# Image tower with experts: centre tap on ScalarE, accumulating scatter, regrouped up projection, last tap in three pieces

### What is the reference?

```python
x = gelu(bn(conv(x, w0)))                       # 3 -> 12 channels, 3x3
y = gelu(bn(depthwise_conv3x3(regions(x))))     # 49 regions of 12x12, 12 channels each
x = gelu(regions_back(bn(grouped_conv1x1(y)) + regions(x)))
x = conv(gelu(conv(gelu(conv(x, 4, stride=4)), 2, stride=2)), 2, stride=2)   # with bn: 25 tokens
h = concat(cls_tok, tokens)
h = h + causal_attention(layernorm(h))          # 12 heads of 16, rotary
x = layernorm(h)
x = x + attention(layernorm(x))
xn2 = layernorm(x)
logits = xn2 @ w_gate                           # 8 experts
gates, idx = softmax(top2(logits))
moe = sum(g[:, None] * (gelu(xn2 @ W1[e] + b1[e]) @ W2[e] + b2[e]) for the two chosen e)
return h + x + moe
```

### What does the change do?

The centre tap of the depthwise convolution becomes three ScalarE passes after the first Gelu; VectorE keeps the other eight, the last of them in three instructions with a signal each, for which the three pieces of the second Gelu wait one by one. In the expert loop the up projection does its six full-height matmuls first and its six half-height ones after, in the order of pairs 1, 2, 0, in six banks that are used for every tile; the turned rows share two of these banks. The gates are computed in the router, per part, and travel with each row of `sorted_x`; a tile's results are multiplied by them and scattered with addition onto `sums`, which holds a copy of `H` from the beginning of the loop. The reading back and the combination on VectorE go, and the output is copied from `sums`, DRAM to DRAM.

```diff
+UPS = (1, 2, 0)
+TAPS = [(dy, dx) for dy in (-1, 0, 1) for dx in (-1, 0, 1) if dy or dx]
@@ PSUM banks of the expert loop
-            return ps[:, 2 * ((v + c // 2) % 2) + c % 2, 0:ET]
+            return ps[:, c, 0:ET]
         def turned(h):
-            return ps[:, 4, h * ET:(h + 1) * ET]
+            return ps[:, h, ET:2 * ET]
@@ sync
             load_rows(0, 0)
+            sp.dma_start(sums[ROWS:].rearrange("(a p) e -> p a e", p=128), filler[:, :, 0:E]).then_inc(sums_set, 16)
+            sp.dma_start(sums[0:ROWS].rearrange("(b t) e -> b t e", t=NTOK), H[:]).then_inc(sums_set, 16)
             load_rows(0, 1)
...
-            for c, (s, m) in enumerate(CMB):
-                sp.dma_start(Y[:, s:s + m], by_token[:, s:s + m]).then_inc(y_back[c], 16)
-            for c, (s, m) in enumerate(CMB):
-                sp.wait_ge(combined, c + 1)
-                sp.dma_start(out[:, s:s + m, :], H[:, s:s + m, :]).then_inc(stored, 16)
+            part = ROWS // OUTS
+            for c in range(OUTS):
+                sp.dma_start(out.rearrange("b t e -> (b t) e")[c * part:(c + 1) * part], sums[c * part:(c + 1) * part]
+                             ).then_inc(stored, 16)
@@ gpsimd, scatter
-                    pool.indirect_dma_start(results[:], bass.IndirectOffsetOnAxis(ap=dest[v % 4][:, a:a + 1], axis=0),
-                                            yt[v % 2][:, a, :], None).then_inc(y_out, 16)
+                    pool.indirect_dma_start(sums[:], bass.IndirectOffsetOnAxis(ap=dest[v % 4][:, a, 0:1], axis=0),
+                                            yt[v % 2][:, a, :], None, compute_op=ALU.add).then_inc(y_out, 16)
@@ tensor, turn_rows
+                if v or not isinstance(i, int):
+                    pe.wait_ge(gelu_done, 3 * t)
@@ tensor, up
-                for p in range(3):
-                    pe.wait_ge(gelu_done, 3 * t + p + 2)
+                pe.wait_ge(gelu_done, 3 * t + 3)
+                for p in UPS:
+                    if p == 0 and inside(i, v + 1):
+                        pe.wait_ge(xf_done, t + 3)
                     for c in (2 * p, 2 * p + 1):
-                        pe.matmul(up_bank(v, c), w1s[u][:, 128 * c:128 * c + 128], xf[u][:, 0, :], start=True, stop=False)
+                        pe.matmul(up_bank(c), w1s[u][:, 128 * c:128 * c + 128], xf[u][:, 0, :], start=True, stop=False)
+                for p in UPS:
                     for c in (2 * p, 2 * p + 1):
                         rows = slice(64 * (c % 2), 64 * (c % 2) + 64)
-                        last = pe.matmul(up_bank(v, c), w1s[u][rows, ...], xf[u][rows, 1, :], start=False, stop=True)
+                        last = pe.matmul(up_bank(c), w1s[u][rows, ...], xf[u][rows, 1, :], start=False, stop=True)
                     last.then_inc(up_mm, 1)
@@ scalar, convolution: end of gelu0, and gelu_dw
+                for j in range(3):
+                    y = slice(4 * j, 4 * j + 4)
+                    act.wait_ge(gelu0_done, 3 * n + j + 1)
+                    act.activation(acc[u][:, y], g0[u][:, y], ACT.Identity, scale=wdw[:, k % NGRP, 4:5]
+                                   ).then_inc(center_done, 1)
-                act.wait_ge(dw_done, n + 1)
                 for j in range(3):
                     y = slice(4 * j, 4 * j + 4)
+                    act.wait_ge(dw_done, 3 * n + j + 1)
@@ scalar, act_step: out_of_turn(i, v + 1) now ahead of all three gelu(i, v, p)
@@ vector, depthwise
-                dve.wait_ge(gelu0_done, 3 * (n + 1))
-                dve.wait_ge(pw_done, 3 * (n - 1) + 6)
-                for t, (tap, dy, dx) in enumerate(RECTS):
+                dve.wait_ge(center_done, 3 * (n + 1))
+                for t, (dy, dx) in enumerate(TAPS):
...
-                    if t == 0:
-                        ins = dve.tensor_scalar(o, src, w, None, ALU.mult)
+                    if t:
+                        dve.wait_ge(dwtap, 7 * n + t)
+                    if t < 7:
+                        dve.scalar_tensor_tensor(o, src, w, o, ALU.mult, ALU.add).then_inc(dwtap, 1)
+                        continue
+                    for j in range(3):
+                        rows = slice(4 * j, min(4 * j + 4, RH - 1))
+                        dve.scalar_tensor_tensor(o[:, rows], src[:, rows], w, o[:, rows], ALU.mult, ALU.add
+                                                 ).then_inc(dw_done, 1)
@@ vector, router, per part, before the ranks
+                link(dve.tensor_tensor(gg[:, 0, part], top[:, part, 1], top[:, part, 0], ALU.subtract))
+                dve.sem_inc(e_ready, 1)
+                dve.wait_ge(e_exp, k + 1)
+                link(dve.tensor_scalar(gg[:, 0, part], gg[:, 1, part], 1.0, None, ALU.add))
+                link(dve.reciprocal(g12[:, 0, part], gg[:, 0, part]))
+                link(dve.tensor_tensor(g12[:, 1, part], gg[:, 1, part], g12[:, 0, part], ALU.mult))
+                link(dve.tensor_copy(XS[:, part, E + 1:E + 2], g12[:, 0, part].unsqueeze(2)))
@@ vector, y_copy
+                dve.wait_ge(y_steps, 2 * t + 2 + 2)
+                for a in range(2):
+                    last = dve.tensor_scalar(yt[u][:, a], yt[u][:, a], dest[v % 4].bitcast(F32)[:, a, 1:2], None, ALU.mult)
+                last.then_inc(y_ready, 1)
@@ vector, end
-            for c, (s, m) in enumerate(CMB):
-                dve.wait_ge(y_back[c], 16)
-                for j in range(TOPK):
-                    for t in range(s, s + m):
-                        last = dve.scalar_tensor_tensor(H[:, t, :], Y[:, t, j, :], g12[:, j, t:t + 1], H[:, t, :],
-                                                        ALU.mult, ALU.add)
-                    link(last)
-                dve.sem_inc(combined, 1)
```

More of the change, by code:

```diff
@@ L78 @@
 DBANK = 6
+UPS = (1, 2, 0)
 PARTS = ((0, 12), (12, 14))
-CMB = [(0, 7), (7, 7), (14, 6), (20, 6)]
+ROWS = NIMG * NTOK
+OUTS = 4
 def bc(ap, dim, n):
@@ L114, in lane @@
     return 64 * (r // RH2) + C1 * (r % RH2)
-RECTS = [(4, 0, 0)] + [(3 * (dy + 1) + dx + 1, dy, dx) for dy in (-1, 0, 1) for dx in (-1, 0, 1) if dy or dx]
+TAPS = [(dy, dx) for dy in (-1, 0, 1) for dx in (-1, 0, 1) if dy or dx]
 ORDER1 = (0, 2, 1, 3)
@@ L229, in vit_tower @@
         X = sb("X", [128, NTOK, E], to=att)
-        XS = sb("XS", [128, NTOK, E + 1], to=att)
+        XS = sb("XS", [128, NTOK, E + 2], to=att)
         N = XS[:, :, 0:E]
@@ L254, in vit_tower @@
         pos = sb("pos", [128, TOPK, NTOK], I32, to=att)
-        id2 = sb("id2", [128, NTOK], I32, to=att)
-        filler = sb("filler", [128, 2, E + 1], to=att)
+        filler = sb("filler", [128, 2, E + 2], to=att)
         full = sb("full", [128, NEXP, MAXT], to=att)
@@ L268, in vit_tower @@
         fill_r = sb("fill_r", [128, NEXP], I32)
-        back = ExitStack()
-        Y = sb("Y", [128, NTOK, TOPK, E], to=back)
-        back.close()
         W1 = sb("W1", [128, NEXP, 3 * HID // 2])
         W2 = sb("W2", [128, NEXP, HC * E])
-        xt = [sb(f"xt{u}", [128, 2, E + 1]) for u in range(2)]
-        dest = [sb(f"dest{v}", [128, 2], I32) for v in range(4)]
+        xt = [sb(f"xt{u}", [128, 2, E + 2]) for u in range(2)]
+        dest = [sb(f"dest{v}", [128, 2, 2], I32) for v in range(4)]
         xf = [sb(f"xf{u}", [128, 2, ET]) for u in range(2)]
@@ L287, in vit_tower, with up_bank @@
         all_values = nc.dram_tensor("all_values", (NIMG, NTOK, E), F32).ap()
-        sorted_x = nc.dram_tensor("sorted_x", (NEXP * ECAP, E + 1), F32).ap()
-        results = nc.dram_tensor("results", (SLOTS + 2 * 128, E), F32).ap()
+        sorted_x = nc.dram_tensor("sorted_x", (NEXP * ECAP, E + 2), F32).ap()
+        sums = nc.dram_tensor("sums", (ROWS + 2 * 128, E), F32).ap()
         ps = ctx.enter_context(nc.psum_tensor("ps", [128, 8, 512], F32))
-        def up_bank(v, c):
-            return ps[:, 2 * ((v + c // 2) % 2) + c % 2, 0:ET]
+        def up_bank(c):
+            return ps[:, c, 0:ET]
         def turned(h):
-            return ps[:, 4, h * ET:(h + 1) * ET]
+            return ps[:, h, ET:2 * ET]
         def rowsof(lane0, lanes, row, n):
@@ L316, in vit_tower @@
         gelu0_done = sem("gelu0_done")
+        center_done = sem("center_done")
         dw_done = sem("dw_done")
@@ L419, in vit_tower @@
         y_landed = sem("y_landed")
-        y_back = [sem(f"y_back{c}") for c in range(len(CMB))]
-        combined = sem("combined")
+        sums_set = sem("sums_set")
         stored = sem("stored")
@@ L542, in _ @@
             sp.wait_ge(y_out, 32 * TILES)
-            sp.wait_ge(up_mm, 3 * TILES)
-            by_token = results[0:SLOTS].rearrange("(b t j) e -> b t j e", b=NIMG, j=TOPK)
-            for c, (s, m) in enumerate(CMB):
-                sp.dma_start(Y[:, s:s + m], by_token[:, s:s + m]).then_inc(y_back[c], 16)
-            for c, (s, m) in enumerate(CMB):
-                sp.wait_ge(combined, c + 1)
-                sp.dma_start(out[:, s:s + m, :], H[:, s:s + m, :]).then_inc(stored, 16)
-            sp.wait_ge(stored, 16 * len(CMB))
+            part = ROWS // OUTS
```

(80 more changed lines are left out.)

### What does the profiler show before the change?

The page is one execution under the profiler, slowest core; times in us unless marked ns, Lnnn a source line. Parts: engine busy times, 40 slices in busy tenths (PEclk is TensorE's granted clock), DMA queues, the critical chain, the costliest instruction groups (busy, mean ns, idle before and its releaser), DMA issues.

```text
span 1879.1 us, 33460 instructions
## 1 busy us (share of the span) xinstructions
PE 1445.5 (77%) x11529; PEld 861.8 (46%) x11529; DVE 1460.2 (78%) x1819; ACT 793.3 (42%) x1636; POOL 675.8 (36%) x1031
## 2 busy tenths in 40 slices
PE   3777878777788887776688988588788049999992
PEld 1233333333333333334645557544468037777772
DVE  3999999999999999992589986557765326666675
ACT  0466566556566656653312221333322024444440
POOL 0222322322232232231368782089951722222221
PEclk9878988897897888887899986789966569999996
DMA  3333433443343343331132230153315211111114
GB/s 112 100 97 99 112 95 89 114 104 98 98 110 98 100 112 98 99 71 27 51 71 52 46 55 1 38 100 55 65 18 217 99 56 53 52 52 52 52 45 179
DMA packets 126709, 152.28 MB, mean 81 GB/s; under 512 B 20023, under 2 KB 109473, under 8 KB 126081
## 3 DMA queue, kind: packets, MB, share of 16 engines
q1 hardware_dynamic: 108385, 117.33, 23.1%
q0 software_dynamic: 18208, 33.39, 7.7%
HBM read 86.38 MB, written 20.88 MB: 57 GB/s over the span
## 4 chain that ended last, share of the span: by engine, by line
DVE 39%; PE 33%; POOL 13%; issue 8%; ACT 2%; DMA 2%; SPq 2%; DVEq 0%; POOLq 0%; ACTq 0%
DVE acc L1231 29%; POOL kbd L588 10%; PE ps L921 5%; PE ps L940 4%; PE ps L924 3%; POOL sorted_x L605 3%; DVE acc L1228 3%; PE ps L653 2%; PE ps L798 2%; PE ps L823 2%; PE ps L941 2%; PE ps L708 1%; PE ps L672 1%; PE ps L885 1%; PE ps L886 1%
## 5 line engine op out<-in xcount | busy, mean ns | idle before, releaser
L1231 DVE SCALAR_TENSOR_TENSOR acc<-g,wdw,acc 128x1936 f32<-128x1936 f32 (+1 forms) x320 | 744.6, 2327 | 11.3
L433 POOL DMA_DIRECT2D patches<-g x392 | 219.0, 592 | 644.8 <-ACT g L989 623.4
L588 POOL TENSOR_TENSOR kbd<-qkT,headmask 96x156 f32<-96x156 f32 x512 | 319.8, 660 | 159.1 <-ACTq L1068 91.4
L653 PE MATMUL ps<-xin,w 45*64 45x384 f32 x2880 | 251.9, 502 | 34.7 <-DMA xin<-in_windows_dram 30.6
L672 PE MATMUL ps<-acc,wpw 64*64 64x384 f32 x960 | 147.0, 686 | 169.7 <-ACT acc L974 150.0
L653 PEld LDWEIGHTS ps<-xin,w 45*64 45x64 f32 x2880 | 121.4, 138 | 159.5 <-issue 93.6
L974 ACT ACTIVATE acc<-acc,sbdw 128x768 f32<-128x768 f32 x120 | 103.5, 925 | 194.3 <-DVE acc L1231 184.9
L966 ACT ACTIVATE g<-ps,sb 128x768 f32<-128x768 f32 x120 | 119.0, 992 | 124.0 <-PE ps L653 123.9
L621 POOL DMA_INDIRECT results<-yt,dest x66 | 67.0, 1015 | 262.1 <-DVE yt L1447 244.1
L672 PEld LDWEIGHTS ps<-acc,wpw 64*64 64x64 f32 x960 | 49.2, 187 | 244.4 <-issue 240.4
L989 ACT ACTIVATE g<-ps,bpw 128x192 f32<-128x192 f32 x480 | 155.4, 440 | 12.2 <-PE ps L677 11.0
(11 more groups left out here) (142 smaller groups left out, 2175.6 us busy)
## 6 DMA issues: line engine op xcount, KB each, us to landing
xin<-in_windows_dram SPq DMA_DIRECT2D x160, 236.2 KB
patches<-g SPq DMA_DIRECT2D x392, 54.0 KB
patches<-g POOLq DMA_DIRECT2D x392, 54.0 KB, 2.7
vrep<-all_values SPq DMA_DIRECT2D x64, 312.0 KB
W<-in_W_dram SPq DMA_DIRECT2D x16, 576.0 KB, 11.2
xt<-sorted_x SPq DMA_DIRECT2D x33, 193.0 KB, 2.4
all_values<-XS SPq DMA_DIRECT2D x26, 192.0 KB, 2.0
b2e<-in_L_ffn_b_dram SPq DMA_DIRECT2D x33, 96.0 KB, 2.9
```

The lines of the kernel that those rows point to most:

```text
L433: eng.dma_start(patches[k % 2][:, h, r, :], g3[k % 2][row0:row0 + C1, r // RH2, :, :]).then_inc((q_loaded if h else p_loaded)[k % 2], 16)
L588: last = pool.tensor_tensor(kbd[sub % 2][:, h, j, :].rearrange("p (g k) -> p g k", g=6), bc(qkT[u][:, 2 + h, :, 4 * sub + j], 1, 6), bc(he ...
L653: last = pe.matmul(rowsof(64 * h, 64, 4 * j + 2 * side, 2), w0[rows, dx, :], xin[k % 2][rows, h, 2 * j:2 * j + 2, dx * BI:dx * BI + ROW], ...
L1231: ins = dve.scalar_tensor_tensor(o, src, w, o, ALU.mult, ALU.add)
```

### How long did it take before?

| | |
|---|---|
| median of 3 runs | 1878.73 us (1876.48 to 1889.78) |
| profiled execution | 1880.95 us, span 1879.1 us |
| granted TensorE clock, mean | 0.855 |
| TensorE busy | 1445.5 us (77%) |
| VectorE busy | 1460.2 us (78%) |
| ScalarE busy | 793.3 us (42%) |
| GpSimd busy | 675.8 us (36%) |
| second Gelu of a step, ScalarE, 128x768, mean | 925 ns, 120 times |
| depthwise taps of 128x1936 and 128x2112, VectorE, means | 2235 and 2419 ns, 160 times each |
| centre tap, VectorE, 128x2304, mean | 1416 ns, 40 times |

### What did the forecast say?

VectorE was taken to bound the convolution and TensorE the expert loop, with a further saving at the end. The terms -30 - 25 + 10 - 13 = -58 us gave 1820 us, range 1798 to 1846.

### Faster or slower?

Change in run time: -3.2%.

The changed kernel took 1822.11 us (median of 4 runs, 1810.46 to 1825.94) against 1877.61 us before (4 runs): a ratio of 0.9682, 95% interval 0.963 to 0.9734. The profiled execution took 1824.37 us, span 1822.5 us, mean granted clock 0.864.

A forecast was written before the change was run, and what follows sets the result against it.

The forecast's parts named there:

- Convolution: Depthwise convolution, VectorE setting the pace: centre tap's move saves 1.42 us a step, splitting the last adds 0.3; net about -30 us.
- the loop turns: In the convolution, where VectorE already waits 2.2 us: ScalarE's added passes were to lose 5 us at each of three.
- Expert loop: Up projection on TensorE: four fewer changes of matmul height at about 0.2 us, -0.8 us a tile, -25 us over 33.
- Start of the loop: Before the second tile's first projection in the expert loop: its load waits behind the 2.6 MB store of H, +8 us.
- routing: In the router, before the expert loop: computing the gates earlier was to add 2 us.
- End: After the expert loop: reload, combination and store, 27.3 us, become one DRAM copy of 12 to 15 us, -13 us.
- The slower outcome that was feared: Expert loop: accumulating scatter takes 14 us a tile, the loop waits 150 us more, ending near 1985 us; chance of slower 0.06.

### Why was the prediction right?

The forecast was 1820 us, and the kernel took 1822.11. The main cause is two engines' work per unit: VectorE's step of the convolution went from 20.23 to 19.03 us, forty times, and TensorE's tile of the expert loop from 9.50 to 8.71 us, 33 times; the shorter end, 13.7 us, is the third part. With the centre tap back on VectorE and the last tap whole the kernel took 1854.86 us, with the old order of the matmuls alone 1840.93 us.

- **Convolution, forecast -30 us (40 x 1.1 less 15 at the loop turns).** The mechanism holds; the step's gain was nearly right, the loss at the turns was put at more than twice its size. A step lost 1.20 us: 1.45 for the centre tap with its gap, less 0.25, of which the three pieces of the last tap are 0.18. At loop turns, where the loops of ten steps begin anew, 5 us were to be lost at each of three. After the first two steps VectorE waits 11.0 us for ScalarE in all against 4.5, so 6.5 and not 15 were given back, at two turns and, 1.6 us of it, at a place where TensorE's granted clock was 0.56. 48.0 - 6.5 is 41.5 of the 41.7 us that the stage lost, from which the first tap's later start takes 5.2 us. Of that 2.6 us is the centre pass ahead of it; the rest is as much as runs of this same convolution differ by, whose first tap came at 35.9, 37.5 and 38.6 us.
- **What the three pieces of the last tap are for was not priced.** They let the second Gelu begin sooner; the forecast counted only their cost. With the last tap whole a step is 18.85 us, but VectorE's waits from the first tap on grow by 7.2 us, 25.4 in place of 18.2, and the stage is the same, 773.7 us against 774.0.
- **Expert loop, forecast -25 us, TensorE still the limit.** Right: -23.4 us from the second to the last tile. With the old order in the new banks a tile takes 9.50 us again. Each of the four saved changes between full-height and half-height matmuls is 0.79 / 4 = 0.2 us. It is not the accumulating into a bank just written that costs it: four full-height instructions in a row, which open their banks, and four half-height ones, which add to them, each take 0.2 us longer than four from the middle of a longer row. On such changes, the Trainium skill's page "TensorEngine Tiling (Array Packing)", Tiling Modes under Key Properties, says that changing the tiling mode drains TensorE; by that rule the gap is paid at each change whatever lies on either side, and the trace agrees, with 0.2 us at each. VectorE, forecast at 8.2 us of a tile, was busy for 220.3 us of the 31 tiles' 270.3, or 7.1 us a tile, and kept clear of the limit by more than was thought.
- **Start of the loop, forecast +8 us; routing, +2 us.** Right in kind, and both too large. The second tile's load waited behind the store of H, but the tile's start was only 6.6 us later; with the load issued ahead of the store the first projection came 5.2 us sooner. The stretch that ends with the last routed row's issue took 131.4 us against 131.3, so no cost of the gates shows there.
- **End, forecast -13 us.** Right as a sum, -13.7: the copy takes 10.5 us where reading back, combining and storing took 27.3, and from the last projection to the landing of the last scatter it is 22.4 us instead of 19.3, since the accumulating scatters of the last three tiles queue up.
- **The slower outcome that was feared, a scatter of 14 us a tile, did not come.** A pair takes 1.55 + 0.30 + 1.55 us on GpSimd and lands 3.5 us after an issue: about 6.9 us, under the 8.71 of a tile. The sum for that case, near 1985 us, left out the 10 us that the forecast itself adds for the loop's start and the routing.
- **What the sum left out.** 10 us between the last tap and GpSimd's last masking of keys, late in the second attention, where the program is the same; 7.1 of them are TensorE's clock level in that one run, as the last section shows. They stood against a convolution that gained 6.5 us more than forecast and a loop start and routing that cost 3.3 us less; the misses nearly cancel, so the closeness of 1820 to 1822 is in part luck.

### What carries over to other kernels?

Price a move per unit of the engine that sets the pace, and then look for the places where that engine already waits, here the loop turns: a pass added on the feeding engine was free in the steady state here and was paid there. Matmuls of unlike height were cheaper in two runs than in alternation, 0.2 us a change, if the PSUM banks can be held open, and single banks were enough while the rest of the pipeline covered the wait. A large store queued ahead of a small load that the next stage needs delays that stage once, by 5.2 us here, and moving one line gives it back.

### What did the runs show of the hardware?

The convolution's tail runs at either of TensorE's two levels, 1.2 or 2.4 GHz, by the run and not by the kernel. The chain of waits, the 32 matmuls of the second strided convolution there, in the kernel before:

```profile
873.82 5.61 PE ps L708 x32
```

in the changed kernel:

```profile
836.84 10.94 PE ps L705 x32
```

in the kernel with the centre tap back on VectorE:

```profile
873.43 10.95 PE ps L706 x32
```

and in the kernel with the second tile's load ahead of the stores:

```profile
836.30 5.61 PE ps L705 x32
```

Over these 32 matmuls the granted clock was 1.00 where they took 5.61 us (2.4 GHz) and 0.50 where they took 10.94 or 10.95 us (1.2 GHz).

The stretches by granted clock, from the end of a wait of 8 to 9 us for patches to the first layer norm, for the changed kernel and then for the one with the second tile's load ahead of the stores (the columns: stretch, length, busy time of TensorE, its weight loads, VectorE, ScalarE and GpSimd, granted clock, DMA share, GB/s):

```profile
829.90:870.60 40.70, 35.75 (x144) 24.17 (x144) 14.83 (x41) 5.01 (x7) 3.20 (x1) 0.71 0.01 3
```

```profile
830.00:862.40 32.40, 27.16 (x144) 20.41 (x144) 14.79 (x40) 5.01 (x7) 3.15 (x1) 0.92 0.01 4
```

The same 144 matmuls, after the same wait, took 8 us more where the clock was 0.71. It happened with either convolution, so the 7.1 us by which the changed kernel's profile is longer from the last tap to the first layer norm are no effect of the change. They are half as much as the 15 us that lie between its lowest and highest run; that those 15 us come from such stretches was not traced, but its shortest run, 1810.46 us, has the highest mean clock, 0.871, and its longest, 1825.94 us, the lowest, 0.859. The Trainium skill's page "TensorE: Matmul & The Clock Gate", Part 1, says that the number of matmuls that run slow in one kernel varies from run to run; the traces agree that it varies, with all of the same 32 matmuls slow in one run (10.94 us) and none in another (5.61 us). Why the level stayed low for all of them in one run was not tried.

An indirect scatter with addition cost more here than the plain one of the kernel before, on both sides: on GpSimd 1587 against 1015 ns, and 3.5 against 2.4 us to landing. In this loop neither is seen until the last three tiles.
